# Layer-norm statistics by bn_stats and bn_aggr, with four output buffers, in a post-norm transformer layer

### What does this kernel compute?

```python
def _layernorm(x, axis=-1, eps=1e-5):
    m = jnp.mean(x, axis=axis, keepdims=True)
    v = jnp.var(x, axis=axis, keepdims=True)
    return (x - m) / jnp.sqrt(v + eps)

# attention: causal, one head of width 1024; ffn: silu(x wg') * (x wu') wd', integer weights / 127
x = _layernorm(x + _L0_attn_ref(x, Wq, Wk, Wv, Wo), axis=-1)
x = _layernorm(x + _L0_ffn_ref(x, w_gate, w_up, w_down), axis=-1)
```

### Which lines change?

The sum and the sum of squares over 1024 features, and the two operations that make the variance of them, are replaced by two bn_stats over 512 features each and one bn_aggr, which gives mean and variance; all on VectorE. The scratch buffer of 4 KB per partition for the squares goes. The result buffers y and outb have four slots where they had two (4 KB more per slot and partition), and their stores four semaphores.

```diff
-    def emit_ln(src_ap, src_keys, dst_ap, dst_keys, sl, stats_eng):
-        b.op(stats_eng, lambda e: e.reduce_sum(s1[:, sl:sl + 1], src_ap, axis=AX.X),
-             reads=src_keys, writes=[("s1", sl)])
-        b.op(stats_eng, lambda e: e.scalar_tensor_tensor(sqbuf[:], src_ap, 1.0, src_ap, ALU.mult, ALU.mult,
-                                                         accum_out=s2[:, sl:sl + 1]),
-             reads=src_keys, writes=[("sqbuf",), ("s2", sl)])
-        b.op("dve", lambda e: e.tensor_scalar_mul(negmean[:, sl:sl + 1], s1[:, sl:sl + 1], -1.0 / D),
-             reads=[("s1", sl)], writes=[("negmean", sl)])
-        b.op("dve", lambda e: e.tensor_scalar(nmean2[:, sl:sl + 1], negmean[:, sl:sl + 1],
-                                              negmean[:, sl:sl + 1], -1.0, ALU.mult, ALU.mult),
-             reads=[("negmean", sl)], writes=[("nmean2", sl)])
-        b.op("dve", lambda e: e.tensor_scalar(var2[:, sl:sl + 1], s2[:, sl:sl + 1],
-                                              1.0 / D, nmean2[:, sl:sl + 1], ALU.mult, ALU.add),
-             reads=[("s2", sl), ("nmean2", sl)], writes=[("var2", sl)])
-        b.op("act", lambda e: e.activation(lnl[:, sl:sl + 1], var2[:, sl:sl + 1], AF.Ln, bias=epsb[:], scale=1.0),
-             reads=[("var2", sl), ("epsb",)], writes=[("lnl", sl)])
+    def emit_ln(src_ap, src_keys, dst_ap, dst_keys, sl, stats_eng="dve"):
+        b.op("dve", lambda e: e.bn_stats(bnst[:, sl, 0:6], src_ap[:, 0:512]),
+             reads=list(src_keys), writes=[("bnst", sl)])
+        b.op("dve", lambda e: e.bn_stats(bnst[:, sl, 6:12], src_ap[:, 512:1024]),
+             reads=list(src_keys) + [("bnst", sl)], writes=[("bnst", sl)])
+        b.op("dve", lambda e: e.bn_aggr(mv[:, sl, :], bnst[:, sl, :]),
+             reads=[("bnst", sl)], writes=[("mv", sl)])
+        b.op("dve", lambda e: e.tensor_scalar_mul(negmean[:, sl:sl + 1], mv[:, sl, 0:1], -1.0),
+             reads=[("mv", sl)], writes=[("negmean", sl)])
+        b.op("act", lambda e: e.activation(lnl[:, sl:sl + 1], mv[:, sl, 1:2], AF.Ln, bias=epsb[:], scale=1.0),
+             reads=[("mv", sl), ("epsb",)], writes=[("lnl", sl)])
...
-        ybuf = ar.alloc("y" + sfx, [P, 2, D], F32)
+        ybuf = ar.alloc("y" + sfx, [P, 4, D], F32)
...
-            emit_ln(r1[:, sl, :], [("r1" + sfx, sl)], ybuf[:, sl, :], [("y" + sfx, sl)], sl, "dve")
-            b.dma("sp", lambda e, t=t, sl=sl: e.dma_start(out=y_dram.ap()[t * P:(t + 1) * P, :], in_=ybuf[:, sl, :]),
-                  reads=[("y" + sfx, sl)], writes=[("ydram", t)], key=f"yst{sl}")
...
+            sl4 = t % 4
+            emit_ln(r1[:, sl, :], [("r1" + sfx, sl)], ybuf[:, sl4, :], [("y" + sfx, sl4)], sl)
+            b.dma("sp", lambda e, t=t, sl4=sl4: e.dma_start(out=y_dram.ap()[t * P:(t + 1) * P, :], in_=ybuf[:, sl4, :]),
+                  reads=[("y" + sfx, sl4)], writes=[("ydram", t)], key=f"yst{sl4}")
...
-        outb = ar.alloc("outb" + sfx, [P, 2, D], F32)
+        outb = ar.alloc("outb" + sfx, [P, 4, D], F32)
```

More of the change, by code:

```diff
@@ L296, in build_program @@
     ri_all = ar.alloc("ri_all", [P, NT], F32)
-    s1 = ar.alloc("s1", [P, 2], F32)
-    s2 = ar.alloc("s2", [P, 2], F32)
+    bnst = ar.alloc("bnst", [P, 2, 12], F32)
+    mv = ar.alloc("mv", [P, 2, 2], F32)
     negmean = ar.alloc("negmean", [P, 2], F32)
-    nmean2 = ar.alloc("nmean2", [P, 2], F32)
-    var2 = ar.alloc("var2", [P, 2], F32)
     lnl = ar.alloc("lnl", [P, 2], F32)
     rstd = ar.alloc("rstd", [P, 2], F32)
-    sqbuf = ar.alloc("sqbuf", [P, D], F32)
     epsb = ar.alloc("epsb", [P, 1], F32)
@@ L338, in emit_ln @@
                                               ALU.add, ALU.mult),
-             reads=list(src_keys) + [("negmean", sl), ("rstd", sl)], writes=dst_keys)
+             reads=list(src_keys) + [("negmean", sl), ("rstd", sl)], writes=list(dst_keys))
     def emit_seq(s):
@@ L506, in emit_seq @@
                  reads=list(kkz) + [("xs", sl), ("ri",)], writes=[("r1" + sfx, sl)])
-            emit_ln(r1[:, sl, :], [("r1" + sfx, sl)], ybuf[:, sl, :], [("y" + sfx, sl)], sl, "dve")
-            b.dma("sp", lambda e, t=t, sl=sl: e.dma_start(out=y_dram.ap()[t * P:(t + 1) * P, :], in_=ybuf[:, sl, :]),
-                  reads=[("y" + sfx, sl)], writes=[("ydram", t)], key=f"yst{sl}")
-            b.dma("pool", lambda e, t=t, sl=sl: e.dma_start(out=ybf_dram.ap()[t * P:(t + 1) * P, :], in_=ybuf[:, sl, :]),
-                  reads=[("y" + sfx, sl)], writes=[("ybf", t)], key=f"ybst{sl}")
+            sl4 = t % 4
+            emit_ln(r1[:, sl, :], [("r1" + sfx, sl)], ybuf[:, sl4, :], [("y" + sfx, sl4)], sl)
+            b.dma("sp", lambda e, t=t, sl4=sl4: e.dma_start(out=y_dram.ap()[t * P:(t + 1) * P, :], in_=ybuf[:, sl4, :]),
+                  reads=[("y" + sfx, sl4)], writes=[("ydram", t)], key=f"yst{sl4}")
+            b.dma("pool", lambda e, t=t, sl4=sl4: e.dma_start(out=ybf_dram.ap()[t * P:(t + 1) * P, :], in_=ybuf[:, sl4, :]),
+                  reads=[("y" + sfx, sl4)], writes=[("ybf", t)], key=f"ybst{sl4}")
             if t % 8 == 7:
@@ L604, in emit_seq @@
                  reads=list(kkz) + [("ys" + sfx, sl)], writes=[("r2" + sfx, sl)])
-            emit_ln(r2[:, sl, :], [("r2" + sfx, sl)], outb[:, sl, :], [("outb" + sfx, sl)], sl, "dve")
-            b.dma("sp", lambda e, t=t, sl=sl: e.dma_start(out=out_d.ap()[s, t * P:(t + 1) * P, :], in_=outb[:, sl, :]),
-                  reads=[("outb" + sfx, sl)], key=f"ost{sl}")
+            sl4 = t % 4
+            emit_ln(r2[:, sl, :], [("r2" + sfx, sl)], outb[:, sl4, :], [("outb" + sfx, sl4)], sl)
+            b.dma("sp", lambda e, t=t, sl4=sl4: e.dma_start(out=out_d.ap()[s, t * P:(t + 1) * P, :], in_=outb[:, sl4, :]),
+                  reads=[("outb" + sfx, sl4)], key=f"ost{sl4}")
         ar.free("wdT" + sfx)
@@ L616, in build_program @@
         emit_seq(s)
-    stats = b.finalize_and_emit(final_wait_keys=["ost0", "ost1"])
+    stats = b.finalize_and_emit(final_wait_keys=["ost0", "ost1", "ost2", "ost3"])
     stats["sbuf_peak"] = ar.peak
```

### Where does the old version spend its time?

How to read it: one execution, slowest core, us unless ns; L and a number is a source line. 1 busy time by engine, 2 the same in 40 slices (tenths; PEclk the granted TensorE clock), 3 DMA queues, 4 the chain that set the end, 5 groups by cost and what they waited for, 6 DMA issues and landing times.

```text
span 3433.2 us, 34395 instructions; the slowest of 8 cores (3420.7 to 3433.2 us)
## 1 busy us (share of the span) xinstructions
PE 2637.1 (77%) x8256; PEld 808.4 (24%) x8256; DVE 581.6 (17%) x882; ACT 320.8 (9%) x629; POOL 32.0 (1%) x60
## 2 busy tenths in 40 slices
PE   0779777878860999968957797778788629999597
PEld 0322111111110333322312331111111103333243
DVE  0000111111330111112320002111113311111044
ACT  0222000100000111100001220001000001111000
POOL 0000000000000000000000000000000000000000
PEclk9988555555555999988978995555555569999799
DMA  9129900000447211123252200000004441110422
GB/s 118 35 44 117 110 0 0 0 0 16 109 115 118 44 37 26 26 50 81 86 112 48 35 16 0 0 0 0 0 15 108 116 89 35 26 38 13 80 99 92
DMA packets 254654, 176.31 MB, mean 51 GB/s; under 512 B 224976, under 2 KB 224976, under 8 KB 253648
## 3 DMA queue, kind: packets, MB, share of 16 engines
q1 hardware_dynamic: 240640, 121.68, 14.6%
q0 software_dynamic: 13840, 52.43, 11.6%
HBM read 121.63 MB, written 69.21 MB: 56 GB/s over the span
## 4 chain that ended last, share of the span: by engine, by line
PE 68%; DMA 9%; issue 9%; SPq 7%; DVE 5%; ACT 1%; DVEq 0%; POOL 0%; ACTq 0%; POOLq 0%
PE PF L550 12%; PE PF L560 12%; PE PF L464 11%; PE PF L419 11%; PE PF L364 7%; PE PF L598 6%; PE PF L388 4%; PE PF L500 4%; DMA xs<-x 3%; SPq L355 3%; PE PB L451 2%; SPq L516 2%; SPq L586 2%; DMA ys_s<-ydram 2%; DVE s L320 1%
## 5 line engine op out<-in xcount | busy, mean ns | idle before, releaser
L550 PE MATMUL PF<-yT_s,wgTb_s 128*128 128x512 bf16 x1536 | 414.9, 380 | 156.5 <-DMA wgTb_s<-wgbf 156.5
L464 PE MATMUL PF<-ET_s,v_s 128*128 128x512 bf16 x640 | 364.4, 587 | 89.8 <-PE PF L464 25.8
L598 PE MATMUL PF<-wdT_s,h_s 128*128 128x512 bf16 x1536 | 370.5, 381 | 80.7 <-DMA wdT_s<-wdbf 80.7
L419 PE MATMUL PF<-kT_s,qT_s 128*128 128x512 bf16 x640 | 357.6, 580 | 89.8 <-PE PF L419 23.0
L560 PE MATMUL PF<-yT_s,wuTb_s 128*128 128x512 bf16 x1536 | 411.3, 377 | 0.0
L500 PE MATMUL PF<-wob_s,aoT_s 128*128 128x512 bf16 x512 | 290.8, 588 | 97.4 <-DVE r_s L505 30.1
L572 DVE TENSOR_TENSOR h_s<-PF,sg_s 128x512 bf16<-128x512 f32 x192 | 123.7, 686 | 797.6 <-PE PF L560 783.0
L364 PE MATMUL PF<-xT_s,wqb_s 128*128 128x512 bf16 x512 | 124.0, 388 | 167.8 <-DMA xT_s<-xbf 159.3
L550 PEld LDWEIGHTS PF<-yT_s,wgTb_s 128*128 128x128 bf16 x1536 | 147.0, 96 | 410.2 <-issue 322.9
L598 PEld LDWEIGHTS PF<-wdT_s,h_s 128*128 128x128 bf16 x1536 | 148.8, 97 | 302.2 <-issue 173.3
L560 PEld LDWEIGHTS PF<-yT_s,wuTb_s 128*128 128x128 bf16 x1536 | 146.7, 96 | 249.9 <-issue 161.6
(11 more groups left out here) (44 smaller groups left out, 773.1 us busy)
## 6 DMA issues: line engine op xcount, KB each, us to landing
xs<-x SPq DMA_DIRECT2D x32, 512.0 KB, 5.1
ydram<-y_s SPq DMA_DIRECT2D x32, 512.0 KB, 2.9
ys_s<-ydram SPq DMA_DIRECT2D x32, 512.0 KB, 4.2
out<-outb_s SPq DMA_DIRECT2D x32, 512.0 KB, 2.9
xbf<-x POOLq DMA_DIRECT2D x2, 4096.0 KB, 41.4
ybf<-y_s POOLq DMA_DIRECT2D x32, 256.0 KB, 6.3
wgbf<-wg POOLq DMA_DIRECT2D x1, 6144.0 KB, 85.8
wubf<-wu POOLq DMA_DIRECT2D x1, 6144.0 KB, 142.4
```

Of the source, the lines that this page charges most:

```text
L419: e.matmul(ap, qT[:, ec, t * P:(t + 1) * P], kT[:, ec, nb * 512:(nb + 1) * 512], start=(ec == 0), stop=(ec == ND - 1)),
L464: e.matmul(ap, vtm[:, cs, vc * P:(vc + 1) * P], ET[:, cs, :], start=(cs == 0), stop=(cs == ncs - 1)),
L550: e.matmul(apg, wgTb[:, slw, dc, hl * P:(hl + 1) * P], yT[:, dc, n * 512:(n + 1) * 512], start=(dc == 0), stop=(dc == ND - 1)),
L598: e.matmul(ap, h_actT[:, hc, t * P:(t + 1) * P], wdT[:, hc, half * 512:(half + 1) * 512], start=(hc == 0), stop=(hc == NH - 1)),
```

### How fast was the old version?

| | before |
|---|---|
| measured time, median of 2 (lowest to highest) | 3437.78 us (3431.22 to 3444.35) |
| profiled execution, its own time | 3434.7 us |
| span of the profiled core | 3433.2 us |
| TensorE matmuls busy | 2637.1 us (77%) |
| VectorE busy | 581.6 us (17%) |
| ScalarE busy | 320.8 us (9%) |
| TensorE share of the chain that ended last | 68% |
| DMA share of that chain | 9% |
| VectorE share of that chain | 5% |

### What was expected?

A ring of residual load, add, norm and store bounds both norm stages, with TensorE almost as slow. Last down projection 11 us, output projections 25 us, first down projection 1.4 us: about 37 us, giving 3402 us, range 3385 to 3430.

### Did it help?

The kernel now needs 1.4% less time.

The changed kernel takes 3396.11 us (median of 11 runs, 3376.88 to 3554.26), the one before in the same comparison 3442.96 us (median of 10). The ratio is 0.9855 with a 95% interval of 0.9814 to 0.9896, so 1.45% faster, about 50 us. The forecast was 3402 us.

What follows compares the result with a forecast made beforehand.

Steps and rivals of the forecast that it cites:

- the ring: In both layer-norm stages, a chain of waits through VectorE and SyncE's queue; one output projection turn takes 11.62 us.
- The statistics: In the norm, bn_stats at 0.65 us each, aggregation with hand-overs 0.5 us: stretch 3.17 to 1.8 us, 1.4 us less a turn.
- The last down projection: At the kernel's end, turns of 9.6 us remove the 9.5 us lag, plus 1.4 us of the last norm: 11 us.
- The output projection: In each sequence 12 to 13 us, mostly from turns after the transposes; 25 us for both.
- the first half is bound by TensorE, so little comes from it: Output projection before the transposes: TensorE sets the pace, so little gain beyond 1.4 us at the half's end.
- seven turns of 1.4 us: Output projection after the transposes: the ring runs behind a TensorE two tiles ahead, so the shorter norm saves 10 us.
- the moved buffers would make weight loads wait for later users: Ahead of a feed-forward stage, larger y buffers lengthen TensorE's wait by more than the norms give: 3460 us.
- The 1.4 us that I put at the end of the first down projection: The first down projection runs at TensorE's pace, so the shorter norm gains 1.4 us only at its end.
- the 37 us of the forecast: Total gain over both output projections and both down projections, about 37 us, if later stages simply start earlier.
- The four slots: In y and outb, four slots instead of two remove no wait that the forecast sees.

### Why was the prediction right, and where its terms were not?

**The main cause.** VectorE's statistics stood in a ring: load the residual, add, normalize, issue the store, and only behind it the load of the next tile, since the load comes after the store in one queue. From the first statistic to Ln took 3.17 us before and 1.90 us after. With the new norm alone, every buffer at its old address, the kernel took 3404.78 us beside 3449.97 us for the kernel before, a ratio of 0.9867 (0.9851 to 0.9883), most of the 0.9855 (0.9814 to 0.9896) that the whole change gave. That it works through the ring is shown by a kernel with the old norm and only the next load queued ahead of the store: ratio 0.9896 (0.9855 to 0.9937), and the last add right behind TensorE's end.

**The statistics.** I put a bn_stats over 512 columns at 0.65 us and the stretch at 1.8 us; they took 0.69 us and 1.90 us. So 1.27 us came off a turn, not 1.4 us.
**The last down projection.** I said that the lag of the last residual add behind TensorE (9.5 us) would go, with 1.4 us of the last norm: 11 us. The lag fell to 0.1 us, and the tail from TensorE's last matmul to the end of the span from 18.6 to 8.7 us, so 9.9 us. That step held.

**The output projection.** I said 12 to 13 us for each sequence; with the norm alone it gave 16.4 and 14.5 us. The step that failed is "the first half is bound by TensorE, so little comes from it". TensorE did set its own pace there, 11.12 us for a tile before and after, and did not wait. But the ring took 11.9 us a turn and fell behind it tile by tile, and the transposing loads between the halves start only behind its last store: there the whole lag was paid. With turns of 11.1 us the first half of sequence 1 (core 3) fell from 83.5 to 77.8 us, 5.7 us that were not in the sum, and TensorE's wait at the transposes from 11.28 to 4.60 us. It is the lag that I had counted in the last down projection and did not count here. Behind the transposes I put seven turns of 1.4 us, 10 us; it was 7.6 us (94.6 to 87.0): all turns but one took 10.2 to 11.1 us, and one took 12.6 us, where the add waited 7.8 us for a residual load that came late.

**The term that was missing.** I feared that the moved buffers would make weight loads wait for later users, 3460 us. They moved, and a wait went away instead. Weight loads of sequence 2 counted on the semaphores of sequence 1, and through old users of the same space each gate load waited for the up load issued just before it: 3.9 us a pair, 2.65 us after. With the semaphores of the transposing loads split by sequence in the kernel before, nothing else changed, the gap between the output projection and the gate projection of sequence 2 fell from 66.2 to 58.0 us and the time by a ratio of 0.9964 (0.995 to 0.9978). With four slots alone, which move the same buffers, the gap fell alike, to 57.8 us. The Trainium skill, DMA: Bandwidth & Descriptors, section "Why a DMA increments its semaphore by 16 and not by 1", asks for "One semaphore per in-flight slot, not one per stream". It says so for stale data, which no run here shows; here the runs show sharing across sequences as 8 us of waiting.

**The sum.** In the traces the three stretches that moved (the output projection with the gap behind it, in each sequence, and the tail) give 53.7 us with the whole change: 41.3 us with the norm alone, about 8 us with the addresses alone. About 2.5 of the 4 us between them lie in the weight loads of sequence 2, from the first gate load to the eighth up load (medians of the cores): 29.1 us before, 30.0 us with the norm alone, 22.8 us with the slots alone, 21.2 us with both. Why both together save more there stays open. The 1.4 us that I put at the end of the first down projection do not show: from its last matmul to the first of the next output projection it is 787 us before and after (medians; 784 to 792 us among the cores). So the 37 us of the forecast missed 4 us of the ring and the 8 us of the false wait; by the ratio the gain was about 50 us (36 to 64 us). The time of 3396.11 us is well inside the range, but that it comes within 6 us of 3402 us is partly luck: terms that were too large (the turns behind the transposes, the first down projection, the tail) stood beside terms put at nothing (the first half, the false wait).

**The four slots.** I saw no wait that they would remove in the ring, and none went: with them alone the output projection took 193.9 us (193.7 before), and the time a ratio of 0.9985 (0.9962 to 1.0007). What they brought is the moved buffers.

### What carries over to other kernels?

When a load of the next tile stands behind a store of this one in the same queue, every instruction between them is paid once per tile, also on an engine that is busy 17% of the span; compare the turn of that ring with the pace of the busiest engine measured where it isn't held up, and either shorten the ring or queue the load first. A ring that is only a little slower than that pace shows no wait of the busiest engine at first; its lag adds up, and is paid at the next point that needs the ring's last turn. When a change moves buffers, list for each stage behind it which waits come from old users of the new space, and on which shared counters; such a wait can come or go with an edit that has nothing to do with it.

### What was not expected of the hardware?

Two bn_stats over 512 columns take 2 x 0.694 = 1.39 us, little more than the plain sum over the same 1024 columns (1.22 us), and replace that sum and the sum of squares (1.22 us more); the aggregation takes 0.21 us. In the output projection the granted clock stayed at 0.50 (1.2 GHz), before and after, though TensorE's waits there (830 to 1120 us, core 6) fell from 15.7 to 4.7 us: in this stage the gain is time saved from waiting, and none of it came from the clock.
